# Attention scores from high and low float32r parts, eight row buffers in the first stage, and expert loops written out

### What does this kernel compute?

```python
def moe(h):                                  # 8192 tokens, 8 experts, top 1
    probs = softmax(h @ gate_w.T + gate_b); idx = argmax(probs)
    pos = running count of idx - 1; keep = pos < capacity       # capacity 1280
    buf[idx, pos] += h * keep
    eout = relu(buf @ w1 + b1) @ w2 + b2     # 128 -> 512 -> 128
    return eout[idx, pos] * max(probs) * keep

def attn(x):
    h = layernorm(x) * ln_scale + ln_bias
    q, k = rope(h @ w_down_q.T @ w_up_q.T), rope(h @ w_down_kv.T @ w_up_k.T)
    v = h @ w_down_kv.T @ w_up_v.T
    return softmax(q @ k.T / sqrt(64)) @ v @ w_out.T + x

x = x + 0.5 * moe(layernorm(x))
x = x + attn(layernorm(x))
x = x + 0.5 * moe(layernorm(x))
```

### Which lines change?

The rotated q and k go to `qk` (now one buffer). ScalarE rounds them to float32r (`qh`), POOL subtracts (`ql`), and each block of scores is the sum of three float32r products: high with high, high with low, low with high. POOL does both cosine products ahead of the sine products. The first stage takes eight row buffers, four of them in `arena`. The loops over experts and over the groups of the first stage are written out. POOL ends its stages without a drain. The array of zeros is twice as wide, and the six small early loads go out after the first quarter of x.

```diff
+RING = 8
-        zeros = sb("zeros", [P, 2 * RW])
+        zeros = sb("zeros", [P, 4 * RESID])
-        qk = sb("qk", [P, 2, 2, SEQ])
+        qk = sb("qk", [P, 2, SEQ])
+        qh = sb("qh", [P, 2, 2, SEQ], F32R)
+        ql = sb("ql", [P, 2, 2, SEQ], F32R)
...
+        ring = [stage[:, k, :, 0:RESID] for k in range(RB)] + [
+            arena[:, 0, HEADS * LAT + k * GT * RESID:HEADS * LAT + (k + 1) * GT * RESID].rearrange(
+                "p (t w) -> p t w", w=RESID) for k in range(RING - RB)]
...
-        def stage_end(eng, k):
-            eng.drain().then_inc(s_stage, 1)
+        def stage_end(eng, k, drained=False):
+            if drained:
+                eng.sem_inc(s_stage, 1)
+            else:
+                eng.drain().then_inc(s_stage, 1)
             eng.wait_ge(s_stage, N_STAGE * k)
...
-            for dst, src in early:
-                sp.dma_start(dst, src).then_inc(s_early, 16)
+                if q == 0:
+                    for dst, src in early:
+                        sp.dma_start(dst, src).then_inc(s_early, 16)
...
-            zero(ffn[0].slots[0:SLOTS, :], 2, SLOTS, s_zeroed[0])
+            zero(ffn[0].slots[0:SLOTS, :], 4, SLOTS, s_zeroed[0])
...
-                with sp.Fori(0, EXP // 2) as i:
+                for i in range(EXP // 2):
...
             def rotate(n, par):
-                for z in range(2):
+                g = nc.gpsimd
+
+                def cos(z):
                     pool.wait_ge(a_raw, n * 2 + (z + 1))
-                    nc.gpsimd.tensor_tensor(qk[:, par, z, :], rope_t[:, z, :], rope[:, 2 * z, :],
-                                            ALU.mult).then_inc(a_cos, 1)
+                    if n >= 1:
+                        pool.wait_ge(a_low, n * 2 + z - 1)
+                    g.tensor_tensor(qk[:, z, :], rope_t[:, z, :], rope[:, 2 * z, :], ALU.mult).then_inc(a_cos, 1)
+
+                def add(z):
                     pool.wait_ge(a_swap[z], n * 32 + 32)
...
+                    g.tensor_tensor(qk[:, z, :], qk[:, z, :], rope_t[:, 2 + z, :], ALU.add).then_inc(a_sum, 1)
+
+                def low(z):
+                    pool.wait_ge(a_high, n * 2 + (z + 1))
+                    g.tensor_tensor(ql[:, par, z, :], qk[:, z, :], qh[:, par, z, :].bitcast(F32), ALU.subtract
+                                    ).then_inc(a_low, 1)
+
+                cos(0)
+                cos(1)
+                add(0)
+                add(1)
+                low(0)
+                low(1)
...
-            with pool.Fori(0, GROUPS // RB) as i:
-                for u in range(RB):
-                    scatter(f, i * RB + u, u)
+            for n in range(GROUPS):
+                scatter(f, n, n % RING)
...
-            stage_end(pool, 1)
+            stage_end(pool, 1, drained=True)
...
             def raw(n, z):
                 if n >= 1:
-                    act.wait_ge(a_qk, n * 2 + (z - 1))
+                    act.wait_ge(a_sum, n * 2 + (z - 1))
                 act.wait_ge(a_up, n * 2 + (z + 1))
                 act.copy(rope_t[:, z, :], ps[:, M_BANK, :]).then_inc(a_raw, 1)
+
+            def high(n, z):
+                if n >= 2:
+                    act.wait_ge(a_s, n * 4 - 4)
+                act.wait_ge(a_sum, n * 2 + (z + 1))
+                act.copy(qh[:, n % 2, z, :], qk[:, z, :]).then_inc(a_high, 1)
...
                 evac(n, par, 1)
+                if n + 1 < STEPS:
+                    high(n + 1, 0)
                 exps(n, par, 2)
+                if n + 1 < STEPS:
+                    high(n + 1, 1)
                 exps(n, par, 3)
                 evac(n, par, 2)
...
             def scores(n, par, v):
                 if v == 0:
-                    pe.wait_ge(a_qk, n * 2 + 2)
-                for h in range(2):
-                    r = h * DH
-                    last = pe.matmul(ps[:, S_BANK + v % 2 * 2 + h, :], qk[r:r + DH, par, 0, v * P:(v + 1) * P],
-                                     qk[r:r + DH, par, 1, :], start=True, stop=True)
+                    pe.wait_ge(a_low, n * 2 + 2)
+                for k, (left, right) in enumerate(((qh, qh), (qh, ql), (ql, qh))):
+                    for h in range(2):
+                        r = h * DH
+                        last = pe.matmul(ps[:, S_BANK + v % 2 * 2 + h, :], left[r:r + DH, par, 0, v * P:(v + 1) * P],
+                                         right[r:r + DH, par, 1, :], start=(k == 0), stop=(k == 2))
                 last.then_inc(a_s, 1)
```

More of the change, by code:

```diff
@@ L112, in macaron_kernel @@
         top, first, total, inv, place1, kept, base, slot, away = (sb(f"route{n}", [P, GT]) for n in range(9))
-        sidx = sb("sidx", [P, RB, GT], U32)
+        sidx = sb("sidx", [P, RING, GT], U32)
         vac = sb("vac", [P, XT])
@@ L140, in macaron_kernel @@
                     for k in range(2)]
-        hid = [rope_t, qk[:, :, :, :].rearrange("p a b s -> p (a b) s")]
+        hid = [rope_t, probs[:, :, :]]
+        ring = [stage[:, k, :, 0:RESID] for k in range(RB)] + [
+            arena[:, 0, HEADS * LAT + k * GT * RESID:HEADS * LAT + (k + 1) * GT * RESID].rearrange(
+                "p (t w) -> p t w", w=RESID) for k in range(RING - RB)]
         wv_in = arena[0:DH, 0, 0:HEADS * LAT].rearrange("p (h r) -> p h r", h=HEADS)
@@ L187, in __init__ @@
                 self.routed = s("routed")
-                self.scat = [s(f"scat{k}") for k in range(RB)]
+                self.scat = [s(f"scat{k}") for k in range(RING if r == 0 else RB)]
                 self.w1 = [s("w1_0"), s("w1_1")]
@@ L229, in macaron_kernel @@
         a_sin = sem("a_sin")
-        a_qk = sem("a_qk")
+        a_sum = sem("a_sum")
+        a_high = sem("a_high")
+        a_low = sem("a_low")
         a_s = sem("a_s")
@@ L328, in _ @@
             sp.wait_ge(s_wvo_mm, PAIRS)
-            ffn_dma(ffn[0], [(par, GROUPS // RB) for par in range(RB)], ffn[1])
+            ffn_dma(ffn[0], [(par, GROUPS // RING) for par in range(RING)], ffn[1])
             def load_y(n):
@@ L430, in scatter @@
                         f.slots, bass.IndirectOffsetOnAxis(ap=sidx[:, par, j:j + 1], axis=0),
-                        stage[:, par, j, 0:f.width], None).then_inc(f.scat[par], 16)
+                        (ring[par] if f.width == RESID else stage[:, par])[:, j, 0:f.width], None
+                        ).then_inc(f.scat[par], 16)
             def store_rows(f):
-                with pool.Fori(0, EXP // 2) as i:
+                for i in range(EXP // 2):
                     for par in range(2):
@@ L447, in rotate @@
             def rotate(n, par):
-                for z in range(2):
+                g = nc.gpsimd
+                def cos(z):
                     pool.wait_ge(a_raw, n * 2 + (z + 1))
-                    nc.gpsimd.tensor_tensor(qk[:, par, z, :], rope_t[:, z, :], rope[:, 2 * z, :],
-                                            ALU.mult).then_inc(a_cos, 1)
+                    if n >= 1:
+                        pool.wait_ge(a_low, n * 2 + z - 1)
+                    g.tensor_tensor(qk[:, z, :], rope_t[:, z, :], rope[:, 2 * z, :], ALU.mult).then_inc(a_cos, 1)
+                def add(z):
                     pool.wait_ge(a_swap[z], n * 32 + 32)
-                    nc.gpsimd.tensor_tensor(rope_t[:, 2 + z, :], rope_t[:, 2 + z, :], rope[:, 2 * z + 1, :],
-                                            ALU.mult).then_inc(a_sin, 1)
+                    g.tensor_tensor(rope_t[:, 2 + z, :], rope_t[:, 2 + z, :], rope[:, 2 * z + 1, :],
+                                    ALU.mult).then_inc(a_sin, 1)
                     pool.wait_ge(a_cos, n * 2 + (z + 1))
                     pool.wait_ge(a_sin, n * 2 + (z + 1))
-                    nc.gpsimd.tensor_tensor(qk[:, par, z, :], qk[:, par, z, :], rope_t[:, 2 + z, :],
-                                            ALU.add).then_inc(a_qk, 1)
+                    g.tensor_tensor(qk[:, z, :], qk[:, z, :], rope_t[:, 2 + z, :], ALU.add).then_inc(a_sum, 1)
[9 more added lines that the diff above has]
+                low(1)
             pool.memset(power[:, :], -0.5)
@@ L502, in _ @@
             scatter(f, BATCH - 1, (BATCH - 1) % 2 * 2)
-            stage_end(pool, 2)
+            stage_end(pool, 2, drained=True)
             pool.wait_ge(s_out, 16 * GROUPS)
@@ L568, in experts @@
             def experts(f):
-                with act.Fori(0, EXP // 2) as i:
+                for i in range(EXP // 2):
                     for par in range(2):
@@ L659, in rows @@
                     t = bass.ds(n * GT + j, 1)
-                    last = act.activation(stage[:, u, j, 0:D], xt(n, j), ACT.Identity, bias=shift1[:, t],
+                    last = act.activation(ring[u][:, j, 0:D], xt(n, j), ACT.Identity, bias=shift1[:, t],
                                           scale=rst1[:, t])
                 last.then_inc(f.row, 1)
-            assert RB == GROUPS // XQ
-            act.wait_ge(f.rs, 1)
-            for n in range(RB):
+            for n in range(GROUPS):
                 if n >= 2:
```

(29 more changed lines are left out.)

### Where does the old version spend its time?

One profiled execution on the slowest core, in us unless ns is written; L12 is line 12 of the kernel. 1 busy time (PEld: TensorE's weight loads), 2 busy tenths in 40 slices (PEclk: granted clock), 3 DMA queues, 4 the chain that ended last, 5 costly groups with the idle time before them and its releaser, 6 DMA issues.

```text
span 2540.0 us, 44118 instructions
## 1 busy us (share of the span) xinstructions
PE 2310.2 (91%) x15008; PEld 1473.2 (58%) x15008; DVE 1634.5 (64%) x3172; ACT 1435.4 (57%) x3465; POOL 1357.5 (53%) x1302
## 2 busy tenths in 40 slices
PE   3499579999999999999999999999999999997797
PEld 3467445665656565656655565565655555554575
DVE  6534246667676767676777776777777767665343
ACT  3322146666666666666666676666666666664221
POOL 5735445546464646564646565656564646453344
PEclk9999879999999999999999999999999999998898
DMA  7354211111111111111111111111111111110432
GB/s 229 113 180 155 69 54 51 42 52 52 52 51 53 52 51 51 51 51 51 51 51 51 53 57 55 47 55 47 55 47 55 46 55 47 51 47 30 134 121 70
DMA packets 101906, 170.30 MB, mean 67 GB/s; under 512 B 17360, under 2 KB 40272, under 8 KB 101392
## 3 DMA queue, kind: packets, MB, share of 16 engines
q1 hardware_dynamic: 91472, 144.59, 17.7%
q0 software_dynamic: 10240, 23.22, 2.6%
HBM read 36.38 MB, written 47.48 MB: 33 GB/s over the span
## 4 chain that ended last, share of the span: by engine, by line
PE 85%; ACT 3%; issue 3%; DVE 3%; DMA 2%; POOL 2%; SPq 1%; POOLq 0%; DVEq 0%; ACTq 0%
PE ps L842 19%; PE ps L855 19%; PE ps L870 19%; PE ps L831 6%; PE ps L762 6%; PE ps L775 6%; PE ps L891 4%; PE ps L883 2%; POOL slot_rows L429 1%; ACT xh L548 1%; PE ps L723 1%; DVE arena L1203 1%; ACT xa L540 1%; PE ps L750 1%; DMA slot_rows<-zeros 1%
## 5 line engine op out<-in xcount | busy, mean ns | idle before, releaser
L597 ACT ACTIVATE probs<-ps,negmax 128x512 f32<-128x512 f32 x1024 | 696.6, 688 | 309.2 <-DVE negmax L1196 308.8
L1196 DVE TENSOR_REDUCE negmax<-ps 128x2 f32<-128x1024 f32 x512 | 625.3, 1221 | 107.8 <-PE ps L842 95.6
L451 POOL TENSOR_TENSOR qk<-rope_t,rope 128x512 f32<-128x512 f32 x256 | 327.9, 1281 | 628.5 <-ACT rope_t L590 628.5
L1203 DVE COPY arena<-ps 128x512 f32<-128x512 f32 x512 | 351.9, 687 | 425.9 <-PE ps L855 425.9
L842 PE MATMUL ps<-qk 64*128 64x512 f32 x2048 | 585.4, 649 | 8.0 <-POOL qk L459 8.0
L855 PEld LDWEIGHTS ps<-ident,probs 128*128 128x128 f32 x4096 | 455.5, 142 | 221.6 <-issue 198.8
L855 PE MATMUL ps<-ident,probs 128*128 128x128 f32 x4096 | 551.4, 278 | 32.9 <-issue 31.4
L870 PE MATMUL ps<-arena,ckv 128*64 128x256 f32 x4096 | 498.8, 385 | 5.0 <-ACT arena L605 4.0
L870 PEld LDWEIGHTS ps<-arena,ckv 128*64 128x64 f32 x4096 | 271.6, 137 | 314.3 <-issue 185.2
L455 POOL TENSOR_TENSOR rope_t<-rope_t,rope 128x512 f32<-128x512 f32 x256 | 327.4, 1279 | 166.3 <-DMA rope_t<-rope_t 166.3
L605 ACT COPY arena<-ps 128x512 f32<-128x512 f32 x512 | 300.1, 586 | 174.8 <-PE ps L855 174.8
(11 more groups left out here) (114 smaller groups left out, 2061.3 us busy)
## 6 DMA issues: line engine op xcount, KB each, us to landing
rope_t<-rope_t SPq DMA_DIRECT2D x512, 128.0 KB, 2.0
stack<-parts SPq DMA_DIRECT2D x64, 256.0 KB, 4.3
slot_rows<-zeros SPq DMA_DIRECT2D x8, 1290.0 KB, 8.3
arena<-slot_rows SPq DMA_DIRECT2D x16, 516.0 KB, 5.3
slot_rows<-zeros SPq DMA_DIRECT2D x1, 5200.0 KB, 18.5
arena<-slot_rows SPq DMA_DIRECT2D x16, 260.0 KB, 4.7
expert_rows<-zeros SPq DMA_DIRECT2D x16, 256.0 KB
w1s<-in_w SPq DMA_DIRECT2D x16, 256.0 KB, 4.1
```

The source lines that it names most:

```text
L451: nc.gpsimd.tensor_tensor(qk[:, par, z, :], rope_t[:, z, :], rope[:, 2 * z, :], ALU.mult).then_inc(a_cos, 1)
L597: act.activation(probs[:, v % 2 * 2 + h, :], ps[:, S_BANK + v % 2 * 2 + h, :], ACT.Exp, bias=negmax[:, v % 2, h:h + 1], accum_out=den[:, p ...
L1196: nc.vector.tensor_reduce(negmax[:, v % 2, :], ps[:, S_BANK + v % 2 * 2:S_BANK + v % 2 * 2 + 2, :], AX, ALU.max, negate=True).then_inc(a_m ...
L1203: nc.vector.tensor_copy(pT[:, par, 1, :, v * P:(v + 1) * P], ps[:, T_BANK + 1, :].rearrange("p (c q) -> p c q", c=GT)).then_inc(a_pTb, 1)
```

### What were the times without the change?

| | |
|---|---|
| median of the runs | 2539.68 us |
| profiled execution | 2541.8 us, span 2540.0 us |
| busy, share of the span | PE 2310.2 us (91%), DVE 1634.5 (64%), ACT 1435.4 (57%), POOL 1357.5 (53%) |
| chain of waits, share of the span | PE 85%, ACT 3%, issue 3%, DVE 3%, DMA 2%, POOL 2% |
| of it by line | scores L842 19%, transposes L855 19%, values L870 19%, `up` L831 6% |
| 0 to 260 us (routing, experts) | PE busy 178.7 us, POOL 136.8 |
| 260 to 340 us (end of the experts, start of attention) | PE busy 37.6 us of 80 |
| six slices of 280 us, 480 to 2160 (attention) | PE busy 269 to 274 us, DVE 198 to 203, ACT 180 to 186, POOL 155 to 161 |
| 2420 to 2540 us (experts at the end) | PE busy 100.4 us of 120 |

### What was predicted before the run?

TensorE was taken to set the pace in attention, busy 269 to 274 of every 280 us. The sum was 2540 - 82 + 20 - 21, about 2457 us, between 2415 and 2515 us 8 times in 10.

### Faster or slower?

The edit saved 1.6% of the run time.

The changed kernel takes 2500.39 us (median of 4 runs, 2495.55 to 2507.08) against 2540.76 us (four runs, the three told ahead of the prediction among them); the ratio is 0.9841 (95% interval 0.9813 to 0.9869), or 40 us less. The forecast was 2457 us. The profiled execution of the kernel after took 2507.08 us, the longest of its four.

What follows compares the result with a forecast made beforehand.

Steps and rivals of the forecast that it cites:

- A group of scores holds TensorE 0.90 us instead of 1.06: Attention scores on TensorE: three float32r rounds, the added one 0.24 us, hold it about 0.90 us instead of 1.06.
- That is on the path and frees 82 us: Attention stage, TensorE: 0.16 us freed in each of 512 score groups shortens the kernel by about 82 us.
- Once in a batch POOL's scatters and roots delay the scores by 1.5 us, 20 us in all: Attention stage, POOL: scatters and roots make scores wait about 1.5 us once a batch, some 20 us over 15 batches.
- The rest returns 25 us, less 4 for a longer start: Outside the scores: eight buffers, no POOL drain and written-out loops return about 25 us; attention's longer start costs 4.
- It ends slower, at about 2600 us, if POOL's way becomes the bound in every pair: Attention, raw rows to scores: waiting 1.1 us more than is freed, 128 times, gives about 2600 us; chance of slower 0.07.

### Why was the prediction wrong?

The main cause of the measured outcome: the change's two new POOL passes for each pair (1.28 us each) left no room for the scatters that POOL issues in the second pair of a batch (eight pairs of heads), and what followed gave back some 43 of the 83 us that were there. With those scatters moved to later pairs, and all work kept, the changed kernel takes 2459.2 us (ratio to the kernel before 0.9671 instead of 0.9841). With the two passes left out, so that the low parts are not made anew, it takes 2460.4 us. The old kernel with the scatters moved gains nothing (1.0007).

The forecast of 2457 us was 43 us too low. Two of its terms make that up in about equal parts: the time that the shorter scores free, some 60 us and not 82, and the price of POOL's lateness, some 43 us and not 20.

- *A group of scores holds TensorE 0.90 us instead of 1.06.* Right: 1190.71 to 1191.61 in the trace after. The round that was added was put at 0.24 us; there the third starts 0.23 us behind the second (1191.28 after 1191.05).
- *That is on the path and frees 82 us.* This step failed by a quarter of its size. With the scatters moved the attention stage takes 1903.1 us, and with float32 scores and the rest of the change 1963.2: 60 us. TensorE is indeed busy for 80.7 us less, but its idle time between its records over that stretch, added up, is 73.0 us instead of 52.4. With shorter scores, waits that were covered come out: 2.46 and 0.58 us a batch in the second and fourth pair instead of 1.87 and 0.30, and 0.45 in the others together.
- *Once in a batch POOL's scatters and roots delay the scores by 1.5 us, 20 us in all.* This step failed too: the place and the engine were right, but the time was about 43 us, over twice the forecast. In the batch followed in the trace, the eighth, the late scores themselves wait 1.88 us, near the forecast. The prediction put what goes with that at nothing. ScalarE passes the lateness on earlier, since the rounding of q stands ahead of exponentials in its program: 1.00 us more. And the granted clock falls: the fourth pair of that batch takes 18.14 us where it takes 15.40 with the scatters moved, at a mean clock of 0.83. The profiled executions with the scatters in place and moved lie further apart than the medians: 51 us over the stage. Of these, 28 us are longer waits of TensorE (100.6 us idle instead of 73.0) and 24 the same products taking longer (1853.7 us busy instead of 1830.1).
- *The rest returns 25 us, less 4 for a longer start.* The sum came out near by luck: without the new scores the other parts gave 24 us (2519.6 beside 2544.4). Of these 12.6 lie ahead of the attention stage, 1.5 behind it, and 10.1 inside it, where nothing was forecast; there TensorE's granted clock was at half for 24.3 us instead of 39.8, and why was not followed. The written-out loops gave nothing that the trace shows: from first to last product the first experts take 157.8 us before and 158.2 after, the second 157.2 both times. The last scatter of the first stage goes out 8.2 us earlier: 1.2 us of this are there at its first scatter already, with the loads moved and the zeros widened, and 7.0 come after it, where the eight buffers act. The end of the first experts without a drain gave about 5: the 5.13 us with nothing running are gone. None of these was tried by itself. The longer start cost 1.1 us and not 4: the first scores come at 328.4 us with the change and at 327.3 without the new scores.
- *It ends slower, at about 2600 us, if POOL's way becomes the bound in every pair.* It became the bound in one pair of eight, and only where scatters came before it. The figure does not follow from its own terms either: 1.1 us more than is freed, 128 times, would be 141 us on top of 2540 - 21, or 2660.

On the clock, the Trainium skill says in "TensorE: Matmul & The Clock Gate", section "HAM oscillation — how this bites in real kernels", that waits for data, when long enough, bring TensorE's clock down, so that the products behind them start at the lower rate. The trace agrees in kind, though each wait here is shorter than those of that section's example: in the eighth batch the granted clock is 0.83 in the fourth pair, behind waits of 1.00 and 1.88 us with 1.06 us of products between them, and 1.00 in that pair with the scatters moved.

### What carries over to other kernels?

When work is moved to an engine with spare time, lay it against the fullest stretch of that engine and not against its average: POOL was busy 56% of the attention stage before, and with two more passes for each pair late once in eight. Price a wait of TensorE with what follows it, the clock and the engines whose fixed order of work passes the lateness on. If the late engine has other work that nobody needs soon, move that first; the same work at another place was worth as much here as not doing the new passes at all.

### What was not expected of the hardware?

Some small operations of VectorE end together with POOL's passes. In the kernel after, on VectorE in the second pair of a batch:

```profile
1204.78 0.19 DVE L1241 RECIPROCAL rden<-den 128x8 f32<-128x8 f32 x1
...
1207.65 1.13 DVE L1134 SCALAR_TENSOR_TENSOR route<-route,spare 128x4 f32<-128x4 f32 x1
1208.81 0.17 DVE L1136 SCALAR_TENSOR_TENSOR stage<-route 128x4 f32<-128x4 f32 x1
...
1209.08 1.14 DVE L1138 TENSOR_TENSOR route<-route,spare 128x4 f32<-128x4 f32 x1
1210.26 1.19 DVE L1139 CAST sidx<-route 128x4 uint32<-128x4 f32 x1
```

and on POOL:

```profile
1204.00 1.29 POOL L469 TENSOR_TENSOR qk<-rope_t,rope 128x512 f32<-128x512 f32 x1 [2.54 <-ACT rope_t L620]
...
1207.48 1.27 POOL L474 TENSOR_TENSOR rope_t<-rope_t,rope 128x512 f32<-128x512 f32 x1
1208.90 1.30 POOL L478 TENSOR_TENSOR qk<-qk,rope_t 128x512 f32<-128x512 f32 x1
1210.16 1.25 POOL L474 TENSOR_TENSOR rope_t<-rope_t,rope 128x512 f32<-128x512 f32 x1
```

Three operations on 128x4 elements take 1.13 to 1.19 us and end at 1208.78, 1210.22 and 1211.45, each within 0.04 us of the end of a pass (1208.75, 1210.20, 1211.41). One that starts between two passes (L1136, at 1208.81) took 0.17 us. Not every operation is held: the reciprocal of 128x8 elements took 0.19 us in the middle of the pass that began at 1204.00. Five microseconds of small operations stand ahead of a copy (1211.65 to 1212.30) that the transposes wait for; they start at 1212.40, and TensorE is idle for 2.62 us before. The profile names no releaser for this wait, but giving those operations out over four places took it away: the second pair takes 14.31 us instead of 17.32. The stall was there before the change too (17.57 us). The Trainium skill states in "SBUF — State Buffer", section "SBUF: two separate sides", that VectorE and GpSimd share a pair of ports, which an operation of VectorE needs when it has two inputs in SBUF or runs in a two-port mode, and that the one that comes second is blocked for a whole instruction; these rows agree, the reciprocal having one input. That the ports are the cause is not shown by a run here.
